# Where a batch's last attention layer is cut between two parts of a pipelined four-layer kernel

## The chip, the core and the metric

The kernel runs on one core of one Trainium2 chip. Its time is the device time of one execution in microseconds (us); lower is better. The engines are TensorE (PE, with its weight loads as PEld), VectorE (DVE), ScalarE (ACT), GpSimd (POOL) and SyncE (SP), which here only issues DMAs.

## The reference

A feature map x of shape (8, 256, 32, 32), float32, goes through four attention layers. With 8 batches, 256 channels and 1024 tokens per batch:

```
x = L0(x)   # q,k,v of 32 channels; softmax(q k) v; projection and residual;
            # then a second, small attention over 128 fixed concepts; residual
x = L1(x)   # q,k of 32 channels, v of 256; softmax over 1024 x 1024 scores; gamma * out + x
x = L2(x)   # group norm; q,k,v of 256 channels, one head; softmax; projection; x + out
x = L3(x)   # group norm; 8 heads of 32 channels; softmax; projection; layer norm; out + x
```

Each softmax is exact: the kernel takes the row maximum of the scores, subtracts it inside the scores' matmul, and takes exp.

## The kernel before, in words

Each batch's work is written as two generators for each engine: a **front** (layers 0, 1 and 2) and a **back** (layer 3). `batches` (line 156) runs them side by side, one front beside one back:

- part "fronts": front(0) beside front(1) and then the head of back(0);
- part "both", six rounds, b = 0 to 5: front(b+2) beside the rest of back(b) and then the head of back(b+1);
- part "backs": the rest of back(6) beside back(7).

In every part each engine follows a written list of turns, `ORDER[part, engine]` (lines 76 to 127): alternating run lengths, the first for the second stream, the next for the first. So the order of instructions on each engine is fixed before the run; engines wait for each other by semaphores. The function `head` (line 148) runs a back until that engine's generator yields the word "head".

Tensors of the fronts have names that begin with fa (batches 0 and 2 to 7) or fb (batch 1), those of the backs with ba (0 to 6) or bb (7).

What a back does, in order: group norm of x (`group_norm`, lines 782 and 1331), q and k of the first four heads (`queries_and_keys(0)`, four projections), v (`values`, line 601), 24 DMAs that stack three float32r parts of q and k in two tensors (`stacks`, line 472), then for u = 0 and u = 1, four heads each:

- **maxima(u)**: 32 tiles. For each, TensorE writes 128 x 1024 scores in PSUM with two matmuls (`max_tile`, line 610) and VectorE reduces them to a row maximum (`maximum`, line 1271). Two pairs of PSUM banks take turns, so tile k waits for the reduction of tile k-2. At the end VectorE turns and rounds the 32 columns (lines 1458 and 1465), and SP writes them as a row beside q (`shift_rows`, line 464);
- **middle(0)**: the four projections for the other four heads;
- **steps(u)**: 16 steps. In each, four score matmuls (line 630), four exps on ScalarE (line 1126), four matmuls with v (line 907), and two adds of the weights on VectorE (line 1435).

Then come the output projection (line 942), the layer norm and the stores. The stacks of u = 1 are issued only when all scores of u = 0 have been made (line 474).

A front has the same kinds of work: layer 0 (eight maxima tiles, 16 small steps, then a chain of small matmuls and VectorE operations for the concepts), layers 1 and 2 (eight maxima tiles and then `chunks`, lines 730, 1018 and 1317: 16 steps of one score and one exp, and two 128 x 512 float32 matmuls with v). In layer 2 a score takes seven matmuls instead of one. GpSimd adds the weights of layers 1 and 2.

In the kernel before, the head of a back ends behind its first maxima: on TensorE behind tile 31 of u = 0 (line 864), on VectorE behind the rounding (line 1466), on SP behind the first `shift_rows` (line 492). On ScalarE it ends behind v in both kernels (line 1142).

Of the kernel before, what the change touches and what calls it, by code (L numbers as in the profile page):

```python
# [1544 lines left out]
```

## Time and profile before

| | us |
|---|---|
| median of 3 runs | 2845.95 (2843.51 to 2847.9) |
| profiled execution: its time | 2845.95 |
| profiled execution: its span | 2843.8 |
| PE busy | 2609.7 (92%) |
| DVE busy | 1860.3 (65%) |
| ACT busy | 1207.4 (42%) |
| POOL busy | 273.1 (10%) |
| mean granted TensorE clock | 0.931 of full speed |

The span runs from the first to the last instruction; the profiled execution's time is 2.15 us more. The two clock levels are 1.00 (2.4 GHz) and 0.50 (1.2 GHz), so a clock of 0.95 in a stretch means that a tenth of it ran at half clock. TensorE's busy time is modelled with the latency of each matmul in it, so it is above the work that the array does; start-to-start times in the timeline tell more.

### The profile page before, as it was taken

How to read it: one execution, taken by the hardware profiler on the slowest of the kernel's cores; microseconds unless marked ns; L12 is line 12 of the kernel's file. 1: busy time of each engine (PE TensorE's matmuls, PEld its weight loads, DVE VectorE, ACT ScalarE, POOL GpSimd, SP SyncE). 2: the span in 40 equal slices, each digit the busy share in tenths (PEclk: the TensorE clock that was granted, in tenths of full speed). 3: DMA queues.
4: the chain of work that ended last, by engine and by line, in shares of the span. 5: the costliest groups of instructions: out<-in, count | busy, mean ns of one | idle time of the engine just before them, and what ended most of it. 6: DMA issues, size and time to landing. Idle time of an engine off the chain costs nothing.

```text
span 2843.8 us, 25566 instructions
## 1 busy us (share of the span) xinstructions
PE 2609.7 (92%) x9636; PEld 1379.6 (49%) x9636; DVE 1860.3 (65%) x1973; ACT 1207.4 (42%) x2073; POOL 273.1 (10%) x138
## 2 busy tenths in 40 slices
PE   7999979989999899998999989998999989978977
PEld 4545644444644456444563545544464445644332
DVE  4533237776577765677566774777657676559986
ACT  3332222626244361634426353362624435232737
POOL 0032110020110202011020201102011020200000
PEclk8999986989999999999999999998999999987989
DMA  2000010100201001010200102011020100122200
GB/s 87 1 0 1 0 45 1 25 21 1 74 1 45 1 30 45 1 45 1 61 14 1 45 1 74 1 23 23 1 74 1 45 1 16 45 45 45 45 1 30
DMA packets 29292, 72.09 MB, mean 25 GB/s; under 512 B 10224, under 2 KB 10416, under 8 KB 28912
## 3 DMA queue, kind: packets, MB, share of 16 engines
q1 hardware_dynamic: 29168, 70.45, 9.9%
q8 instruction: 76, 1.25, 0.2%
q14 instruction: 48, 0.39, 0.0%
HBM read 11.40 MB, written 8.39 MB: 7 GB/s over the span
## 4 chain that ended last, share of the span: by engine, by line
PE 73%; DVE 16%; ACT 4%; issue 3%; SPq 3%; DMA 1%; DVEq 0%; ACTq 0%
PE ps L744 14%; PE ps L630 11%; PE ps L597 11%; PE ps L616 9%; PE ps L907 7%; PE ps L829 6%; DVE fa_nmx L1273 3%; PE ps L605 3%; DVE ba_nmx L1273 3%; SPq L483 2%; PE ps L686 2%; DVE accb L1435 2%; PE ps L815 2%; DVE bb_nmx L1273 1%; PE ps L826 1%
## 5 line engine op out<-in xcount | busy, mean ns | idle before, releaser
L1273 DVE TENSOR_REDUCE ba_nmx<-ps 128x1 f32<-128x1024 f32 x448 | 531.9, 1219 | 205.5 <-PE ps L616 204.1
L1126 ACT ACTIVATE prb<-ps 128x512 f32<-128x512 f32 x896 | 490.4, 600 | 350.0 <-PE ps L630 328.0
L1435 DVE TENSOR_TENSOR accb<-accb,prb 128x1024 f32<-128x1024 f32 x336 | 402.3, 1218 | 121.9 <-ACT prb L1126 121.5
L744 PE MATMUL ps<-pr,h 128*128 128x512 f32 x896 | 433.7, 607 | 0.7
L997 ACT ACTIVATE pr<-ps 128x512 f32<-128x512 f32 x336 | 195.5, 598 | 480.6 <-PE ps L829 270.6
L630 PE MATMUL ps<-qs,ks 97*128 97x512 f32 x896 | 371.1, 490 | 8.7 <-ACT prb L1126 8.6
L616 PE MATMUL ps<-ks,qs 96*128 96x512 f32 x896 | 356.4, 503 | 15.6 <-DMA ks<-part 8.4
L630 PEld LDWEIGHTS ps<-qs,ks 97*128 97x128 f32 x896 | 168.0, 204 | 265.1 <-ACT prb L1126 175.2
L907 PE MATMUL ps<-prb,vb 128*32 128x512 f32 x1792 | 252.6, 637 | 2.3 <-ACT prb L1126 2.2
L616 PEld LDWEIGHTS ps<-ks,qs 96*128 96x128 f32 x896 | 175.3, 203 | 158.5 <-issue 97.1
L1273 DVE TENSOR_REDUCE fa_nmx<-ps 128x1 f32<-128x1024 f32 x168 | 198.7, 1216 | 80.8 <-PE ps L815 56.4
L744 PEld LDWEIGHTS ps<-pr,h 128*128 128x128 f32 x896 | 172.5, 194 | 139.5 <-issue 122.5
L531 POOL TENSOR_TENSOR acc<-pr 128x1024 f32<-128x1024 f32 x28 | 66.4, 2370 | 1718.6 <-ACT pr L997 1513.1
L829 PE MATMUL ps<-q2k 128*128 128x512 f32 x672 | 181.5, 407 | 0.0
L597 PE MATMUL ps<-hb,w 128*128 128x512 f32 x368 | 171.3, 611 | 3.8 <-ACT hb L1049 2.4
L531 POOL TENSOR_TENSOR acc<-acc,pr 128x1024 f32<-128x1024 f32 x56 | 135.9, 2427 | 267.5 <-ACT pr L997 267.5
L829 PEld LDWEIGHTS ps<-q2k 128*128 128x128 f32 x672 | 133.0, 198 | 36.2 <-issue 6.2
L597 PE MATMUL ps<-h,w 128*128 128x512 f32 x272 | 129.3, 602 | 0.5 <-DVE bb_nmx L1273 0.5
L597 PEld LDWEIGHTS ps<-hb,w 128*128 128x128 f32 x368 | 71.3, 196 | 92.5 <-issue 84.9
L1056 ACT ACTIVATE part<-ps,vec 128x512 fp32r<-128x512 f32 x64 | 43.7, 687 | 167.2 <-PE ps L597 156.6
L616 PE MATMUL ps<-ks,q2k 96*128 96x512 f32 x224 | 88.3, 492 | 28.0 <-DVE fa_nmx L1273 21.6
L630 PE MATMUL ps<-q2k,ks 97*128 97x512 f32 x224 | 103.6, 494 | 10.8 <-ACT q2k L985 9.3
(300 smaller groups left out, 3010.0 us busy)
## 6 DMA issues: line engine op xcount, KB each, us to landing
qs<-part SPq DMA_DIRECT2D x168, 128.0 KB, 2.4
ks<-part SPq DMA_DIRECT2D x168, 128.0 KB, 2.4
xm<-in_x SPq DMA_DIRECT2D x8, 1024.0 KB, 5.8
out<-prb SPq DMA_DIRECT2D x28, 256.0 KB, 2.2
q2k<-part SPq DMA_DIRECT2D x48, 128.0 KB, 2.4
w<-in_weights SPq DMA_DIRECT2D x1, 2592.0 KB, 8.7
out<-pr SPq DMA_DIRECT2D x4, 256.0 KB, 2.0
qs<-ba_nmx_r SPq DMA_DIRECT2D x56, 4.0 KB, 1.8
```

The costliest lines, as they stand in the source:

```text
L531: pool.tensor_tensor(o.acc[:], before if jg == 1 else o.acc[:], now, ALU.add).then_inc(o.summed[n].sem, 1)
L597: mm = pe.matmul(o.ps[0:m, bank, :], wcol(name, kt, m0, m), src[:, kt, cols(ic)], start=kt == 0, stop=kt == CH - 1)
L605: mm = pe.matmul(o.ps[:, bank + t // 2, (t % 2) * C:(t % 2 + 1) * C], src[:, kt, tile(4 * half + t)], wcol(name, kt, 0, C), start=kt == 0, ...
L616: mm = pe.matmul(o.ps[:, bank + jc, :], queries[0:STACK, tile(it)], keys[0:STACK, cols(jc)], start=True, stop=True)
L630: return pe.matmul(o.ps[:, bank, :], keys[0:ROW + 1, tile(jt)], queries[0:ROW + 1, cols(ic)], start=True, stop=True)
L744: mm = pe.matmul(o.ps[:, 2 + ch, :], o.v[:, jt, tile(ch)], o.pr[:, t % 4, :], start=jt == 0, stop=jt == NT - 1)
L829: mm = pe.matmul(o.ps[:, bank, :], kpart[:, kt, keys], qpart[:, kt, cols(ic)], start=False, stop=kt == CH - 1 and kpart is o.kl2)
L907: mm = pe.matmul(o.ps[L * g:L * g + L, 2, :], o.vb[:, jt, L * (QUAD * u + g):L * (QUAD * u + g + 1)], weights3(o, s, g), start=jt == 0, st ...
L997: act.activation(o.pr[:, t % 4, :], o.ps[:, bank, :], ACT.Exp).then_inc(o.exped[n].sem, 1)
L1126: act.activation(weights3(o, s, g), o.ps[:, turn3[score_use(s, g) % 3], :], ACT.Exp)\
L1273: dve.tensor_reduce(o.nmx[:, head, it:it + 1], o.ps[:, bank:bank + 2, :], AX.XY, ALU.max, negate=True).then_inc(o.max_sb[n].sem, 1)
L1435: dve.tensor_tensor(o.sums[pair], o.pairs[(s - 1) % 2][pair] if j == 1 else o.sums[pair], o.pairs[s % 2][pair], ALU.add).then_inc(done.sem, 1)
```

## The change

The head of a back ends earlier. On TensorE it now ends behind the second half of v and on VectorE behind taking that half; on SP it ends behind the first stacks, ahead of the first `shift_rows`. The 32 maxima tiles of u = 0, their rounding and the row's DMAs thereby move from the end of one part to the start of the next: from "fronts" to the first round of "both" for batch 0, from one round to the next for batches 1 to 5, and from the last round to "backs" for batch 6. Of the 15 lists of turns 13 are new (all but POOL's of "backs" and SP's of "both"); no instruction is added, removed or made another size.

```diff
@@ the table ORDER: all lists are new, two lines as an example
     ("fronts", "SP"): (
-        8,),
+        7,),
...
@@ SP
                 def back(b):
                     for u in range(CH):
                         yield from stacks(b, u)
-                        yield from shift_rows(b, u)
                         if u == 0:
                             yield "head"
+                        yield from shift_rows(b, u)
@@ TensorE
                         values("v3", o.hb, 2 * half, half).then_inc(o.v_ps[3].sem, 1)
-                        yield
+                        yield "head" if half else None
...
                             max_tile(b, 3, QUAD * NT * u + k, o.queries[:, g, :], o.keys[:, g, :], it, 2 * (k % 2))
-                            yield "head" if u == 0 and k == QUAD * NT - 1 else None
+                            yield
@@ VectorE
                     take_values(b, 3, 1, o.vb, 2)
-                    yield
+                    yield "head"
...
                         dve.tensor_copy(o.nmx_r[:], o.nmx_t[:]).then_inc(o.max_r[3].sem, 1)
-                        yield None if u else "head"
+                        yield
```

The new lists of turns are not the old ones with 32 turns moved; they interleave the two streams otherwise. Two places show it. Line numbers of the changed kernel are four higher from line 492 on.

**The start of a middle round on VectorE.** L1273 (L1277 after) is a maximum, fa_nmx of the front's layer 0 and ba_nmx of the back's u = 0; part is the low half of a back projection; accb is a back step's add; pr, q2k, ks, vgo belong to layer 0. Before:

```order
L1268 SCALAR_TENSOR_TENSOR part<-ps,vec,part 128x512 x2
L1375 COPY pr<-ps 32x1024
L1262 TENSOR_TENSOR q2k<-ps,q2k 32x1024
L1262 TENSOR_TENSOR ks<-ps,ks 32x1024
L1379 COPY vgo<-ps 128x8x32
L1268 SCALAR_TENSOR_TENSOR part<-ps,vec,part 128x512
L1273 TENSOR_REDUCE fa_nmx<-ps 128x1 x2
L1268 SCALAR_TENSOR_TENSOR part<-ps,vec,part 128x512
L1273 TENSOR_REDUCE fa_nmx<-ps 128x1 x5
L1435 TENSOR_TENSOR accb<-prb 128x1024
L1273 TENSOR_REDUCE fa_nmx<-ps 128x1
L1278 CAST fa_nmx_r<-fa_nmx 128x8
```

After:

```order
L1266 TENSOR_TENSOR ks<-ps,ks 32x1024
L1277 TENSOR_REDUCE ba_nmx<-ps 128x1
L1383 COPY vgo<-ps 128x8x32
L1277 TENSOR_REDUCE fa_nmx<-ps 128x1
L1277 TENSOR_REDUCE ba_nmx<-ps 128x1
L1277 TENSOR_REDUCE fa_nmx<-ps 128x1 x4
L1277 TENSOR_REDUCE ba_nmx<-ps 128x1
L1277 TENSOR_REDUCE fa_nmx<-ps 128x1 x2
L1277 TENSOR_REDUCE ba_nmx<-ps 128x1 x2
L1277 TENSOR_REDUCE fa_nmx<-ps 128x1
L1282 CAST fa_nmx_r<-fa_nmx 128x8
L1277 TENSOR_REDUCE ba_nmx<-ps 128x1 x24
```

The back's 32 maxima (3 of them just ahead of the piece shown) stand among and behind the eight of layer 0, where before the low parts (part) and the first adds (accb) stood; these now come behind the last maximum.

**From layer 1's last sum to layer 2's first projections on TensorE.** L616 (L620) are maxima tiles of u = 1, two matmuls each; L751 (L755) is layer 1's last sum of weights; fa_gn_mv and fa_gn_var are the group norm of the front's layer 2; L597 on h is layer 2's projection; L630 and L907 on qs and prb are the back's steps of u = 1. Before:

```order
L751 MATMUL ps<-acc,ones 128x512
L616 MATMUL ps<-ks,qs 128x512 x2
L786 MATMUL ps<-fa_gn_mv,cst 128x2
L630 MATMUL ps<-qs,ks 128x512 x3
L790 MATMUL ps<-fa_gn_var,cst 128x2
L630 MATMUL ps<-qs,ks 128x512 x3
L907 MATMUL ps<-prb,vb 32x512 x4
L630 MATMUL ps<-qs,ks 128x512 x4
L907 MATMUL ps<-prb,vb 32x512 x4
L630 MATMUL ps<-qs,ks 128x512 x3
L597 MATMUL ps<-h,w 128x512 x2
```

After:

```order
L755 MATMUL ps<-acc,ones 128x512
L620 MATMUL ps<-ks,qs 128x512 x26
L790 MATMUL ps<-fa_gn_mv,cst 128x2
L794 MATMUL ps<-fa_gn_var,cst 128x2
L601 MATMUL ps<-h,w 128x512 x2
L634 MATMUL ps<-qs,ks 128x512 x5
L601 MATMUL ps<-h,w 128x512 x4
L634 MATMUL ps<-qs,ks 128x512
L911 MATMUL ps<-prb,vb 32x512 x4
L634 MATMUL ps<-qs,ks 128x512 x3
L601 MATMUL ps<-h,w 128x512 x2
```

Before, one maxima tile is left behind the sum, and steps of the back stand between and behind the group norm's two matmuls; after, 13 tiles are left, and the first projection follows the group norm with no step ahead of it.

## Rows read from the trace of the kernel before

**Rows 1.** The page's first part: busy time of each engine over the span.
```profile
PE 2609.7 (92%) x9636; PEld 1379.6 (49%) x9636; DVE 1860.3 (65%) x1973; ACT 1207.4 (42%) x2073; POOL 273.1 (10%) x138
...
```

**Rows 2.** Busy time by stretch: the five stretches of one middle round.
```profile
core 0: us, PE busy (x) PEld busy (x) DVE busy (x) ACT busy (x) POOL busy (x), PEclk, DMA share, GB/s
1142.00:1248.50 106.50, 97.75 (x419) 45.35 (x417) 77.10 (x78) 63.91 (x108) 0.00 (x0) 0.95 0.11 25
1248.50:1300.00 51.50, 50.70 (x145) 28.45 (x146) 38.80 (x35) 12.32 (x22) 17.26 (x8) 0.94 0.05 12
1300.00:1319.30 19.30, 12.30 (x38) 5.75 (x37) 13.25 (x25) 8.82 (x18) 0.00 (x0) 0.66 0.01 2
1319.30:1394.30 75.00, 71.06 (x308) 34.52 (x306) 50.76 (x52) 47.50 (x84) 0.00 (x0) 1.00 0.02 8
1394.30:1479.90 85.60, 85.41 (x294) 56.30 (x295) 51.07 (x57) 18.44 (x30) 16.73 (x8) 0.98 0.22 56
```

**Rows 3.** Timeline of TensorE (start us, us, what), layer 2's chunks.
```profile
start us, us, engine line op out<-in xcount [idle before <-releaser]
1094.64 1.57 PE L829 MATMUL ps<-q2k 128*128 128x512 f32 x6
1096.05 0.64 PE L616 MATMUL ps<-ks,qs 96*128 96x512 f32 x2
1096.53 1.88 PE L744 MATMUL ps<-pr,h 128*128 128x512 f32 x4
...
1099.40 1.53 PE L829 MATMUL ps<-q2k 128*128 128x512 f32 x6
```

**Rows 4.** Timeline of VectorE, layer 1's maxima at the full clock.
```profile
...
1237.18 8.04 DVE L1273 TENSOR_REDUCE fa_nmx<-ps 128x1 f32<-128x1024 f32 x7
...
```

**Rows 5.** Busy time by stretch: the first round's start and the last part.
```profile
421.60:461.40 39.80, 36.60 (x63) 16.19 (x64) 35.70 (x31) 0.00 (x0) 0.00 (x0) 0.50 0.00 0
461.40:572.90 111.50, 101.18 (x418) 46.66 (x417) 76.58 (x75) 61.76 (x104) 0.00 (x0) 0.91 0.11 24
2494.00:2550.00 56.00, 41.91 (x135) 22.28 (x134) 27.06 (x40) 19.47 (x35) 0.00 (x0) 0.82 0.25 57
2550.00:2750.00 200.00, 177.11 (x732) 76.83 (x731) 187.30 (x172) 99.57 (x187) 0.00 (x0) 0.88 0.14 32
2750.00:2844.00 94.00, 70.81 (x294) 25.73 (x293) 58.66 (x61) 61.70 (x111) 0.00 (x0) 0.92 0.06 23
```

**Rows 6.** Timeline of VectorE, batch 0's maxima alone at half clock.
```profile
...
430.57 2.36 DVE L1273 TENSOR_REDUCE ba_nmx<-ps 128x1 f32<-128x1024 f32 x2 [0.18 <-PE ps L616]
433.12 1.23 DVE L1273 TENSOR_REDUCE ba_nmx<-ps 128x1 f32<-128x1024 f32 x1 [0.19 <-PE ps L616]
```

**Rows 7.** Timeline, start of a middle round: TensorE, then VectorE.
```profile
...
1141.89 1.02 PE L751 MATMUL ps<-acc,ones 128*128 128x512 f32 x2
1142.75 3.60 PE L597 MATMUL ps<-hb,w 128*128 128x512 f32 x8
...
1153.15 0.68 PE L660 MATMUL ps<-cst,pr 32*128 32x32 f32 x8
...
1154.63 0.43 DVE L1379 COPY vgo<-ps 128x256 f32<-128x256 f32 x1
...
```

**Rows 8.** Timeline of TensorE, the back's steps beside layer 2's projections.
```profile
...
1325.44 1.07 PE L907 MATMUL ps<-prb,vb 128*32 128x512 f32 x8
...
1329.28 1.07 PE L907 MATMUL ps<-prb,vb 128*32 128x512 f32 x8
```

**Rows 9.** Timeline of SP's queue, the stacks of the back's second round.
```profile
...
1235.10 7.51 SPq L483 DMA_DIRECT2D qs<-part  x12
1242.66 7.59 SPq L483 DMA_DIRECT2D ks<-part  x12
```

**Rows 10.** Timeline, from layer 1's last sum to layer 2's projection.
```profile
...
1299.60 1.02 PE L751 MATMUL ps<-acc,ones 128*128 128x512 f32 x2
...
1305.11 2.46 DVE L1336 BATCH_NORM_STATS2 fa_gn_bst<-xm 128x6 f32<-128x512 f32 x4
...
1308.08 0.56 PE L786 MATMUL ps<-fa_gn_mv,cst 128*128 128x2 f32 x2 [7.00 <-DVE fa_gn_mv L1341]
...
```

**Rows 11.** Groups of instructions of VectorE over one round (1197 to 1537).
```profile
...
L1435 DVE TENSOR_TENSOR accb<-accb,prb 128x1024 f32<-128x1024 f32 x49 | 58.9, 1219 | 20.5 <-ACT prb L1126 20.5
...
```

More of the change, by code:

```diff
@@ L77 @@
     ("fronts", "PE"): (
[4 rows of a table removed]
[4 rows of a table added]
     ("both", "PE"): (
[12 rows of a table removed]
[13 rows of a table added]
     ("fronts", "ACT"): (
-        4, 4, 10, 1, 1, 1, 2, 2, 2, 1, 2, 1, 1, 1, 1, 11, 2, 3, 4, 4, 20, 2, 1, 1, 2, 3, 1, 2, 2, 1, 2, 1, 3, 4,
-        3, 4, 1, 5, 2, 2, 1, 1, 5, 3, 1, 1, 2, 2, 3, 2, 3, 1, 3, 4, 3, 19, 8,),
+        0, 4, 4, 10, 1, 2, 2, 3, 1, 2, 1, 2, 14, 2, 2, 4, 4, 2, 1, 1, 1, 1, 7, 2, 4, 1, 1, 1, 9, 5, 1, 1, 1, 1,
+        2, 1, 1, 3, 1, 1, 2, 3, 4, 12, 13, 2, 1, 1, 1, 1, 4, 4, 2, 4, 1, 6, 1, 5, 8,),
     ("both", "ACT"): (
-        2, 3, 1, 1, 12, 1, 2, 2, 2, 2, 1, 2, 3, 2, 2, 1, 1, 2, 2, 1, 2, 5, 2, 1, 13, 1, 3, 1, 15, 3, 2, 1, 9,
-        23, 2, 1, 2, 1, 5, 1, 10, 1, 2, 1, 6, 1, 2, 1, 5, 1, 2, 1, 2, 1, 9, 1, 5, 1, 28, 1, 2, 1, 2, 1, 1, 1, 4,
-        1, 1, 18,),
+        0, 23, 10, 1, 4, 1, 15, 2, 1, 1, 4, 1, 37, 1, 1, 5, 1, 1, 1, 19, 2, 1, 7, 1, 2, 2, 2, 1, 1, 1, 12, 1, 2,
+        1, 5, 1, 43, 2, 4, 2, 1, 1, 3, 1, 5, 5, 1, 12,),
     ("backs", "ACT"): (
-        8, 74, 69, 2, 1, 5, 1, 1, 2, 2, 1, 62, 2, 1, 1, 1, 3, 2, 2, 1, 2, 2, 7, 1, 8, 1, 6, 1, 51,),
[3 rows of a table added]
     ("fronts", "DVE"): (
-        4, 1, 2, 1, 6, 10, 5, 3, 3, 2, 6, 3, 2, 4, 4, 1, 1, 1, 2, 8, 3, 1, 29, 2, 2, 1, 2, 1, 2, 28, 1, 1, 2, 3,
-        1, 3, 1, 1, 1, 1, 3, 1, 1, 4, 50,),
+        0, 4, 1, 2, 1, 2, 1, 1, 2, 3, 7, 5, 3, 3, 2, 6, 3, 2, 4, 4, 2, 1, 3, 1, 3, 1, 25, 3, 1, 1, 2, 1, 2, 2,
+        2, 10, 1, 3, 1, 3, 1, 1, 1, 2, 2, 1, 3, 11, 4, 1, 3, 2, 2, 1, 1, 4, 16,),
     ("both", "DVE"): (
[3 rows of a table removed]
[3 rows of a table added]
     ("backs", "DVE"): (
[3 rows of a table removed]
[5 rows of a table added]
     ("fronts", "POOL"): (
-        8, 8, 8, 3, 1, 5,),
+        1, 1, 3, 1, 4, 6, 6, 1, 1, 1, 1, 6, 1,),
     ("both", "POOL"): (
-        0, 7, 1, 9,),
+        0, 6, 1, 10,),
     ("backs", "POOL"): (
@@ L125 @@
     ("backs", "SP"): (
-        6, 6, 1, 1, 9, 2, 1,),
+        6, 7, 8, 1, 1, 1, 1, 1, 1,),
 }
```

48 rows, old and new, of the table ORDER are left out of this document.

## The prediction

> **What bounds the kernel now.** I read the page first: TensorE is busy for 92% of the span, no other engine for more than 65% [rows 1]. Then one middle round of 338 us, cut at the marks that the waits and the timeline show [rows 2]: S1 (106.5 us), where the back's 16 steps of u = 0 run beside layer 0, with the front's layer 1 projections and maxima at its end; S2 (51.5), layer 1's chunks with the 32 maxima tiles of u = 1 woven in; S3 (19.3), from layer 1's last sum to layer 2's first projection; S4 (75.0), layer 2's projections and maxima beside the steps of u = 1, and the back's end; S5 (85.6), layer 2's chunks with the next batch's projections and its 32 tiles of u = 0. The reader is to see that S2 and S5 have TensorE busy for 98 to 100% and the others not: S3 holds a 7.00 us wait and runs at a clock of 0.66 [rows 2, 10]. The 38 us of maxima on VectorE in S5 stand beside TensorE work that needs VectorE for little else (51.07 busy of 85.60). So the two heavy parts of TensorE each hide one set of maxima. The timeline prices the pieces. A step of layer 2's chunks takes 4.76 us (1094.64 to 1099.40) with three tiles in it, and a tile of two matmuls 0.47 (1096.05 to 1096.53) [rows 3]; a maximum on VectorE follows the last after 1.15 us (8.04 for seven) [rows 4], or after 1.27 when batch 0's tiles run alone at half clock (433.12 less 430.57, for two) [rows 6]; a projection takes 1.73 (10.4 us for six) [rows 7]; a step of the back 2.1 (3.84 less one projection) [rows 8].
>
> **The change part by part.** Work is the same; what counts is which engine a stretch waits for once the tiles of u = 0 stand at the start of a round.
>
> S5 loses 32 tiles, 32 x 0.47 = 15.0 us of TensorE. It was full, so it goes to 70.6. Exps and GpSimd's sums, which have 3.35 us for each step, stay hidden (ACT busy 18.44, POOL 16.73 of 85.6 [rows 2]). That is -15.0; bounds -16 and -12.
>
> S1 is cut in two. First the tiles. From layer 2's last sum at 1141.89 to layer 0's copy at 1154.63 the chain of sum, inverse, residual, projection, high and low parts takes 12.7 us [rows 7], and only four back tiles fit into it (the order has three and one ahead of that copy). Before, four back projections filled TensorE there; now two tiles do. Behind it VectorE has 8 + 28 = 36 maxima, 36 x 1.15 = 41.4, with the copy 0.4: 54.5 us. TensorE has 0.47 to do for each 1.15 at first, and where batch 0's tiles ran alone like that, the clock stood at 0.50 for 39.8 us [rows 5]. I take 1.27 for the first half and 1.5 us for layer 0's small matmuls at half clock: 58. Then the steps of u = 0 with what is left of layer 0 and layer 1's start. TensorE: 16 x 2.1 = 34, six projections 10.4, v of layer 1 and layer 0's last four matmuls, in columns six projections more, 10.4, eight tiles 3.8, layer 0's chain, sums and shift about 5: 64. VectorE: 28 adds of 1.2 = 34 [rows 11], eight maxima 9.2, and some 17 for low parts, transposes, residuals and copies: 60. Two engines that near to each other, tied by the exps (ScalarE was busy for 63.91 in the old S1 [rows 2]), will not reach the larger sum; S1 before had a loss of more than a tenth. I add 6: 70. S1 is 128 instead of 106.5: +21.5; bounds 54.5 + 64 (+12) and 60 + 76 (+30).
>
> S2. The tiles of u = 1 now start behind nine steps of layer 1 instead of three, since the steps of u = 0 end later and the stacks take SP 15.1 us (7.51 and 7.59) [rows 9]. 19 tiles are left in it: 16 x 1.96 (a score and as many columns as one projection) = 31.4, tiles 8.9, sum and first exp 2, waits 2.7: 45, -6.5; bounds -8 and -3.
>
> S3. 13 tiles now stand behind layer 1's last sum instead of one. VectorE does 12 or 13 maxima at 1.15 to 1.27 (15.5), the last four operations of the chunk (some 2.8) and the statistics (2.46 [rows 10] and a short one): 21 us until TensorE can take the mean, where it was 8.5 (1299.60 to 1308.08). The chain from there to the projection is mean, four small VectorE operations, variance, two on ScalarE, three on VectorE and the scaled x, about 6 bare. So 27 instead of 19.3, +7.7; and the three steps of the back that were done in the old stretch are not done, since their row comes behind the 13 tiles. They fall to S4: +6, and +3 for a start at half clock, as at 1308; -4 because four of layer 2's tiles are woven in earlier and the end has shorter waits. S4 +5. Bounds for both together +3 and +21.
>
> Sum of a middle round: -15.0 + 21.5 - 6.5 + 7.7 + 5 = +12.7, to 351. There are five full ones (from the first layer 1 chunk on): +63.5.
>
> The start. Before, batch 0's tiles run alone from 421.6 to 461.4 (39.8), and the first round's S1 takes 111.5 to 572.9 [rows 5]. Now TensorE's first two tiles wait for the same stacks at 421.6, and from there it is the new S1, 57 + 70 = 127 instead of 151.3: -24; bounds -34 and -12. The reordered rest of "fronts" I take at nothing (bounds -6 and +6): TensorE is its bound both ways.
>
> The last round has S2 to S5 behind that: -6.5 + 7.7 + 5 - 15 = -8.8.
>
> "backs". From the last sum at about 2494 to the end VectorE is busy 27.06 + 187.30 + 58.66 = 273.0 of 350 us [rows 5]. It gets 32 maxima, 37 us: 310. The new order puts batch 6's maxima beside batch 7's group norm, where VectorE idled 29 of 56 us, and runs the last steps of both batches side by side, where 35 of 94 us were idle. It adds two waits: batch 7's stacks behind batch 6's maxima (about 5), and batch 6's second stacks, 15.1 us with 3.7 of TensorE work ahead of the next tile (11); the order keeps batch 7's scores behind them. 310 + 16 + a tail of 32 = 358: +8; bounds -15 and +35.
>
> Total: 63.5 - 24 - 8.8 + 8 = +38.7. The profiled execution's span is 2843.8 and its time 2845.95, equal to the median, so the sum needs no shift: 2885 us.
>
> A page speaks against this change as well: the Trainium skill, Perfetto Trace Analysis, section Identifying Performance Opportunities, Optimization Strategy, says that where the most contended engine changes over time, interleaving those regimes may help. By that rule the new order, which takes the VectorE-heavy maxima out of the TensorE-heavy chunks, is slower; the trace agrees in that S5 was at 85.41 of 85.60 with both in it [rows 2].
>
> On the clock: batch 0's tiles ran at 0.50, the lower level, with TensorE waiting only 0.2 us before each [rows 5, 6]. The Trainium skill, TensorE: Matmul & The Clock Gate, section Loop structure matters more than you think, has a VectorE copy between matmuls leave the clock up; this trace differs for tiles that alternate with reductions. By the page the first half of S1's tiles would take some 2 us less in a round, 10 in all: 2875.
>
> **The rivals.**
> (a) Faster, on the other side. The lists weave the two streams so well that only the forced parts are paid: S1 at its lower bound, because layer 1's maxima, which ran alone with TensorE at 12.5 us for 4.7 of work just ahead of 1248.5, are now hidden behind steps (+12.5), S3 and S4 +5, S2 -6.5, S5 -15: -4 in a round. Then -20 - 30 - 16 + 3 = -63: 2783; halfway to my sum it is 2834. For it: VectorE is never full in a round (231 of 338). Against it: it is full in the first 55 us of the new one. It decides from +5 us in a round downward: 5 x 5 - 24 - 9 + 8 = 0.
> (b) No change: TensorE's work is the bound, the same in both, and the stalls only move: +5 in a round, 2846. For it: 92% busy. Against it: that busy time has latencies in it, and S1, S3 have real waits.
> (c) Much slower: in the tile part of S1 the half clock holds through layer 0's scores and sums. There 18 tiles, 16 scores and eight pairs of matmuls are 20 us at the full clock, just what 18 maxima take (20.7); at half clock TensorE is the bound with up to 40. Ten of that more in each round, and S3's slow start 3 more: +25, 5 x 25 - 18 - 2 + 15 = 120: 2966. For it: [rows 6]. Against it: with work beside each tile TensorE would be nearly always busy, and in S3 the clock came back while the steps ran.
>
> **How the numbers follow.** Forecast 0.63 (own range 2858 to 2925), (a) 0.17, (b) 0.08, (c) 0.12. Within 0.2% (5.7 us) is what a measurement of this kernel can't tell from no change. Of (a) a third lies just below that, and the range goes down to 2833 for it and up to 2932 for the near part of (c), which leaves some 0.2 out. Faster 0.17, same 0.08, slower 0.75.
>
> **What would show it.** S5 at 70 to 72 us with TensorE full; VectorE nearly full for 40 us at the start of each round with TensorE's clock at 0.5 in part of it; a wait of TensorE for VectorE of 12 us or more ahead of layer 2's group norm; batch 0's tiles no longer alone from 421 to 461; a middle round of 345 to 358. It is wrong if a round takes under 343, if S1 stays under 120, or if "backs" moves by more than 30 either way.

## The result

The changed kernel takes 2929.23 us (median of 4 runs, 2924.70 to 2931.28), the kernel before beside it 2846.14 (2843.51 to 2847.9): a ratio of 1.029, 95% interval 1.0272 to 1.0308, so 83 us slower. The forecast had the direction, and the range (2833 to 2932) holds the time, but the likeliest time was 2885: less than half of the loss.

The profiled execution took 2927.05 us with a span of 2924.9, 81.1 more than the one before. The page's first part, which answers to [rows 1]:

```profile
PE 2673.6 (91%) x9636; PEld 1380.7 (47%) x9636; DVE 1857.2 (63%) x1973; ACT 1210.1 (41%) x2073; POOL 270.2 (9%) x138
```

The same 9636 matmuls kept TensorE busy for 64 us longer, and VectorE for no longer. The busy time by stretch of a middle round, cut at the same marks as [rows 2] (S1 to S5):

```profile
core 0: us, PE busy (x) PEld busy (x) DVE busy (x) ACT busy (x) POOL busy (x), PEclk, DMA share, GB/s
1139.10:1273.10 134.00, 121.80 (x475) 59.10 (x473) 111.71 (x108) 62.98 (x105) 0.00 (x0) 0.91 0.01 2
1273.10:1316.30 43.20, 42.68 (x133) 22.63 (x130) 27.71 (x24) 13.34 (x24) 16.70 (x8) 1.00 0.31 70
1316.30:1341.60 25.30, 15.11 (x33) 6.75 (x31) 23.25 (x35) 3.73 (x7) 0.00 (x0) 0.64 0.00 0
1341.60:1422.20 80.60, 79.46 (x337) 38.06 (x337) 50.81 (x50) 50.81 (x90) 0.00 (x0) 0.96 0.00 1
1422.20:1490.70 68.50, 68.50 (x232) 43.25 (x232) 17.17 (x30) 20.46 (x34) 16.79 (x8) 1.00 0.30 77
```

S5 shrank and S1 and S3 grew, as forecast. The last column but two is the granted clock: S1 ran at 0.91 instead of 0.95, S3 at 0.64. Over the round TensorE is busy for 327.6 us against 317.2 before (the same sum over [rows 2]), and idle for 24.0 against 20.7. So of the 13.5 us by which a round grew, 10 are TensorE's own matmuls taking longer and 3 are waits.

S1 from close by, the changed kernel above and the kernel before below, in steps of 12, 12, 12 and 25 us from layer 2's last sum:

```profile
1139.10:1151.10 12.00, 7.96 (x29) 4.00 (x27) 8.77 (x10) 6.28 (x8) 0.00 (x0) 1.00 0.00 0
1151.10:1163.10 12.00, 9.50 (x19) 5.44 (x20) 11.79 (x12) 0.00 (x0) 0.00 (x0) 0.57 0.00 1
1163.10:1175.10 12.00, 10.01 (x30) 6.27 (x28) 9.87 (x10) 3.30 (x5) 0.00 (x0) 0.58 0.00 0
1175.10:1200.10 25.00, 23.11 (x84) 10.32 (x82) 22.52 (x20) 7.92 (x14) 0.00 (x0) 1.00 0.00 1
```

```profile
1141.90:1153.90 12.00, 11.92 (x35) 5.31 (x33) 7.66 (x12) 7.56 (x11) 0.00 (x0) 1.00 0.01 1
1153.90:1165.90 12.00, 10.15 (x33) 6.16 (x34) 11.44 (x12) 5.30 (x10) 0.00 (x0) 0.72 0.00 0
1165.90:1177.90 12.00, 11.25 (x59) 4.72 (x59) 8.08 (x9) 9.89 (x19) 0.00 (x0) 1.00 0.01 1
1177.90:1202.90 25.00, 24.79 (x124) 9.39 (x122) 14.14 (x13) 18.29 (x36) 0.00 (x0) 1.00 0.00 1
```

VectorE is nearly full at 1151 to 1163 with TensorE at half clock, as the prediction said it would be. Weighted with the clock, TensorE did 8.0 + 5.4 + 5.8 = 19.2 us of full-speed work in the first 36 us, before 11.9 + 7.3 + 11.3 = 30.5. Both engines look loaded there, and it is on which of them S1 waits for that my reasoning went wrong, as the experiments show.

Two more places. In S3 TensorE walks through 13 tiles, each behind a maximum, up to layer 2's mean, and in the last part it waits for batch 6's stacks:

```profile
1316.28 1.02 PE L755 MATMUL ps<-acc,ones 128*128 128x512 f32 x2
...
1333.56 1.22 PE L620 MATMUL ps<-ks,qs 96*128 96x512 f32 x2 [0.51 <-DVE ba_nmx L1277]
1335.28 1.22 PE L620 MATMUL ps<-ks,qs 96*128 96x512 f32 x2 [0.50 <-DVE ba_nmx L1277]
1336.78 0.59 PE L790 MATMUL ps<-fa_gn_mv,cst 128*128 128x2 f32 x2 [0.28 <-DVE fa_gn_mv L1345]
...
2687.69 1.06 PE L923 MATMUL ps<-accb,ones 128*32 128x512 f32 x8
2700.91 2.07 PE L620 MATMUL ps<-ks,qs 96*128 96x512 f32 x4 [12.16 <-DMA ks<-part]
```

The one wait of 7.00 us in [rows 10] became ten short ones, which together are no longer (6.5 us up to the mean). What is longer is the stretch from the sum to the mean, 20.5 us (1316.28 to 1336.78) instead of 8.5: between the waits TensorE now does 13 tiles, the later ones at 1.2 us each with the clock down. The wait of 12.16 us is the one the prediction priced at 11.

### The profile page after: what moved, and what is told of

It reads as the page before. It is cut to its first block, busy times and chain, and to the rows that moved or that the text cites. A ratio compares the mean times of both kernels' runs of the same rounds, so it can differ in the third digit from the quotient of the medians.

```text
span 2924.9 us, 25567 instructions
## 1 busy us (share of the span) xinstructions
PE 2673.6 (91%) x9636; PEld 1380.7 (47%) x9636; DVE 1857.2 (63%) x1973; ACT 1210.1 (41%) x2073; POOL 270.2 (9%) x138
## 4 chain that ended last, share of the span: by engine, by line
PE 74%; DVE 18%; ACT 4%; issue 2%; SPq 1%; DMA 0%; DVEq 0%; ACTq 0%
PE ps L748 15%; PE ps L601 12%; PE ps L634 11%; PE ps L911 7%; PE ps L620 7%; DVE ba_nmx L1277 6%; PE ps L833 6%; PE ps L609 5%; DVE fa_nmx L1277 3%; PE ps L690 2%; PE ps L819 2%; ACT prb L1130 2%; DVE bb_nmx L1277 1%; DVE accb L1439 1%; PE ps L830 1%
## 5 line engine op out<-in xcount | busy, mean ns | idle before, releaser
L1277 DVE TENSOR_REDUCE ba_nmx<-ps 128x1 f32<-128x1024 f32 x448 | 529.9, 1216 | 96.8 <-PE ps L620 94.4
L620 PE MATMUL ps<-ks,qs 96*128 96x512 f32 x896 | 374.6, 524 | 84.4 <-DVE ba_nmx L1277 64.1
L748 PE MATMUL ps<-pr,h 128*128 128x512 f32 x896 | 421.3, 595 | 1.6 <-ACT tmp L1029 1.0
L1439 DVE TENSOR_TENSOR accb<-accb,prb 128x1024 f32<-128x1024 f32 x336 | 394.0, 1217 | 14.8 <-ACT prb L1130 14.2
L634 PE MATMUL ps<-qs,ks 97*128 97x512 f32 x896 | 354.4, 471 | 13.9 <-ACT prb L1130 13.3
L620 PEld LDWEIGHTS ps<-ks,qs 96*128 96x128 f32 x896 | 182.3, 227 | 266.3 <-DVE ba_nmx L1277 185.6
L634 PEld LDWEIGHTS ps<-qs,ks 97*128 97x128 f32 x896 | 161.6, 194 | 266.0 <-ACT prb L1130 201.0
L911 PE MATMUL ps<-prb,vb 128*32 128x512 f32 x1792 | 241.2, 611 | 2.9 <-ACT prb L1130 2.2
L535 POOL TENSOR_TENSOR acc<-pr 128x1024 f32<-128x1024 f32 x28 | 66.4, 2370 | 1766.8 <-ACT pr L1001 1608.3
L1277 DVE TENSOR_REDUCE fa_nmx<-ps 128x1 f32<-128x1024 f32 x168 | 199.8, 1216 | 43.6 <-PE ps L819 37.6
L1326 DVE TENSOR_TENSOR tmp<-tmp,rden 128x512 f32<-128x512 f32 x56 | 49.8, 909 | 271.4 <-ACT rden L1013 271.4
L601 PE MATMUL ps<-hb,w 128*128 128x512 f32 x368 | 179.2, 634 | 13.5 <-DVE ba_nmx L1277 9.2
L833 PE MATMUL ps<-q2k 128*128 128x512 f32 x672 | 173.2, 393 | 0.0
L601 PE MATMUL ps<-h,w 128*128 128x512 f32 x272 | 139.1, 644 | 14.7 <-ACT h L1053 14.7
L833 PEld LDWEIGHTS ps<-q2k 128*128 128x128 f32 x672 | 126.9, 189 | 42.2 <-issue 16.3
L601 PEld LDWEIGHTS ps<-hb,w 128*128 128x128 f32 x368 | 73.4, 203 | 104.8 <-issue 85.3
L634 PE MATMUL ps<-q2k,ks 97*128 97x512 f32 x224 | 119.7, 561 | 1.0 <-ACT pr L1001 0.8
L620 PE MATMUL ps<-ks,q2k 96*128 96x512 f32 x224 | 99.0, 539 | 22.7 <-DVE ks L1266 11.9
```

Source lines behind the costliest of these rows:

```text
L535: pool.tensor_tensor(o.acc[:], before if jg == 1 else o.acc[:], now, ALU.add).then_inc(o.summed[n].sem, 1)
L601: mm = pe.matmul(o.ps[0:m, bank, :], wcol(name, kt, m0, m), src[:, kt, cols(ic)], start=kt == 0, stop=kt == CH - 1)
L620: mm = pe.matmul(o.ps[:, bank + jc, :], queries[0:STACK, tile(it)], keys[0:STACK, cols(jc)], start=True, stop=True)
L634: return pe.matmul(o.ps[:, bank, :], keys[0:ROW + 1, tile(jt)], queries[0:ROW + 1, cols(ic)], start=True, stop=True)
L748: mm = pe.matmul(o.ps[:, 2 + ch, :], o.v[:, jt, tile(ch)], o.pr[:, t % 4, :], start=jt == 0, stop=jt == NT - 1)
L833: mm = pe.matmul(o.ps[:, bank, :], kpart[:, kt, keys], qpart[:, kt, cols(ic)], start=False, stop=kt == CH - 1 and kpart is o.kl2)
```

## The experiments

Where the 81.1 us of the two traces lie, by the marks named in the prediction: the fronts end at 398.6 instead of 386.4 (+12.2), the first S1 is 171.6 from there instead of 186.5 (-14.9), five rounds take 1757.6 instead of 1690.8 (+66.8), the last S2 to S5 217.6 instead of 229.9 (-12.3), the backs, from the last sum to the end, 379.5 instead of 350.2 (+29.3). A short name such as e1 stands for a run from here on; a trace is of one execution, a time the median of several.

**The fronts alone (e1).** Lists of "fronts" of before, without their last turns of the second stream:

```diff
     ("fronts", "DVE"): (
-        0, 4, 1, 2, 1, 2, 1, 1, 2, 3, 7, 5,
+        4, 1, 2, 1, 6, 10, 5, 3, 3, 2, 6, 3,
...
+        1, 1, 4, 16,),
```

> The changed kernel with the five lists of "fronts" taken from the kernel before (without their last 32 turns on TensorE, 34 on VectorE and one on SyncE, which are the tiles of u = 0 and their shift). Everything from "both" on is the changed kernel's. Theory A: the 12.2 us by which the fronts end later (398.6 instead of 386.4) are a loss of the new order alone, which weaves layer 0 of the two batches the other way round; taking the old order back gives them back: 2929 - 12 = 2917 us, with layer 2's last sum at 386 to 387 and the first S1 still near 135. Theory B: the later end is the price of something that the new start needs (a batch 0 that is further ahead), and the first S1 grows by what the fronts save: 2927 to 2931, with S1 near 147.

2912.89 us (2910.18 to 2916.48), ratio 1.024 (1.0224 to 1.0256): 16.3 less. The fronts end at 386.8, and the first S1 takes 168.9 from there instead of 171.6, so nothing is given back. The fronts end at 386.4 to 389.2 in the eight traces with the old lists and at 397.9 to 405.1 in the ten with the new, so the 12.2 us of the two traces are near the low end. The same 40 us of layer 0 and 1, in the changed kernel and then with the old lists:

```profile
120.00:160.00 40.00, 35.23 (x107) 21.26 (x107) 23.46 (x24) 9.76 (x12) 0.00 (x0) 0.83 0.00 0
```

```profile
120.00:160.00 40.00, 39.03 (x131) 23.56 (x130) 21.06 (x19) 13.62 (x19) 8.34 (x4) 1.00 0.00 1
```

The new weave leaves TensorE 4.8 us of waits there, and the granted clock is 0.83 instead of 1.00. Over the whole fronts TensorE is busy for 367.1 us against 358.5 and idle for 31.5 against 27.9: most of the 12 us are matmuls that take longer, the rest are waits. Theory A holds.

**Tiles over the stacks' wait in the backs (e2).** The last nine tiles of batch 7 stand behind batch 6's last sum:

```diff
     ("backs", "PE"): (
...
-        2, 1, 1, 2, 2, 1, 1, 1, 4, 2, 3, 1, 1, 1,
+        2, 1, 39, 13, 2, 4, 1, 1, 1, 5, 1, 4, 1, 7,
```

> The changed kernel with one stretch of the lists of "backs" altered: the last nine tiles of u = 0 of batch 7 and its four projections come behind batch 6's last sum of u = 0 on TensorE, and their ten or eleven maxima behind batch 6's adds on VectorE, so that they stand beside the 15 us in which SyncE brings batch 6's stacks of u = 1. Theory A: both the 12.2 us wait of TensorE at 2700.9 and VectorE's nine maxima ahead of it are on the path, so that the steps end up to 10 us earlier and the wait is filled: 2929 - 10 = 2919 us (2915 to 2923), the wait under 5 us. Theory B: the path in the backs is the sum of VectorE's work, and its idle time there was covered by ScalarE's exps, which come no faster: 2926 to 2931, the adds end no earlier, and the wait only changes its place.

2921.97 us (2919.68 to 2922.54), ratio 1.027 (1.0256 to 1.0284): 7.3 less, and 371.9 instead of 379.5 from the last sum to the end. No wait on a DMA of over 1 us is left between 2640 and 2720. Theory A, at three quarters of its price.

**The new backs against the old ones with the tiles alone (e10).** The lists of "backs" of before, with batch 6's 32 tiles ahead:

```diff
     ("backs", "PE"): (
-        0, 9, 1, 4, 1, 6, 1, 2, 1, 2,
+        0, 34, 2, 1, 6, 1, 2, 7, 1, 3,
```

> The changed kernel with the lists of "backs" taken from the kernel before, batch 6's tiles of u = 0 with their maxima and shift put ahead of them. Theory A: the new order of the backs is worth having, though the backs became 29 us longer: with the old one batch 6's tiles run alone (40 us), 2929 + 10 = 2939 us (2934 to 2946). Theory B: the new order is itself the loss in the backs (its two waits for stacks), and the old one with the tiles alone is no slower: 2915 to 2930.

2939.21 us (2936.14 to 2944.89), ratio 1.0334 (1.0315 to 1.0352): 10 more, the backs 390.6. Theory A: the new order of the backs is worth 10 us and yet leaves +29.

**The cut alone (e8).** All lists of before, the tiles' turns moved from the end of a part to the start of the next:

```diff
     ("both", "DVE"): (
-        3, 3, 1, 2, 1, 4, 1, 2, 2, 1, 25, 1,
+        36, 4, 1, 2, 1, 5, 1, 1, 11, 1, 1, 2,
```

> The changed kernel's earlier cut with the lists of before: the turns of the 32 tiles, the 32 maxima with their two last operations and the shift are taken from the end of a part and put ahead of the next part's first turn, and nothing else is reordered. Theory A: the tiles of every batch then run alone at the start of a round, as batch 0's did before (39.8 us), and layer 2's chunks lose 15: a round of 338 + 24.8 = 362.8 instead of 351.5, backs 350 + 40 = 390; 2846 + 5 x 24.8 - 15 + 40 = 2995 us (2975 to 3010). Then the new lists won back some 11 us of each round. Theory B: the new lists do no good, since VectorE's 37 us are on the path wherever they stand at the start of a round: a round of 350 to 353, 2925 to 2945.

3026.18 us (3025.39 to 3026.88), ratio 1.0638 (1.062 to 1.0656), 31 above theory A's 2995 and 16 above its range. A round takes 368.5, S1 155.0:

```profile
1158.90:1171.00 12.10, 7.38 (x17) 3.46 (x15) 9.27 (x10) 2.21 (x4) 0.00 (x0) 0.74 0.00 0
1171.00:1207.00 36.00, 32.44 (x55) 13.72 (x54) 31.37 (x29) 0.00 (x0) 0.00 (x0) 0.50 0.00 1
```

As in [rows 5] (0.50 for 39.8 us), the tiles that run alone here are at a clock of 0.50, for 36 us. Of the 30.5 us that the cut costs a round, the new lists won back 17. Theory A had the tiles' 36 to 40 us but not the first line: in the 12 us behind the sum TensorE was busy for 11.92 before and is for 7.38 here, since the back's work that filled them now comes behind the tiles.

**Half of VectorE's work on the tiles of u = 0**, in the changed kernel (e3a) and in the kernel before (e3b):

```diff
+                    wide = 1 if n == 3 and count < QUAD * NT else 2
-                    dve.tensor_reduce(o.nmx[:, head, it:it + 1], o.ps[:, bank:bank + 2, :], AX.XY, ALU.max,
+                    dve.tensor_reduce(o.nmx[:, head, it:it + 1], o.ps[:, bank:bank + wide, :], AX.XY, ALU.max,
```

> The changed kernel, in which the 32 maxima of u = 0 of layer 3 in each batch read only one of a tile's two banks (128x512 instead of 128x1024; it leaves out the maximum over the other half of the keys, which only shifts the exponent). TensorE's work is the same, VectorE has some 32 x 0.55 = 18 us less for a batch. Theory A: the start of a round waits for VectorE. 28 maxima stand in its tile part, so S1 falls by about 15 us, from 134 to 119, and a round from 351.5 to 336; the first S1 falls as much, the backs by 10 or more: 2929 - 5 x 15 - 15 - 10 = 2829 us (2810 to 2845). Theory B: TensorE, at the granted clock of 0.57 in that part, is the limit there: S1 falls by less than 5, and the kernel stays above 2895.

> The same edit in the kernel before, where these maxima stand in layer 2's chunks, which are full of TensorE's work. Theory A: nothing in the rounds (338 us, S5 still 85 to 86), about -12 where batch 0's tiles run alone (421.6 to 461.4: 1.27 us a tile, not under TensorE's own 0.94 at half clock) and -5 to -15 in the backs: 2826 us (2815 to 2836). So the distance between the two kernels, 83 us, goes to under 20. Theory B: S5 too waits for VectorE at times, and the rounds fall by 3 us or more each: under 2810.

The kernel before went as theory A says: 2829.44 us (2828.87 to 2830.9), ratio 0.9946, rounds unchanged, S1 of the first round 177.9 instead of 186.5, backs 343.5 instead of 350.2. The changed kernel did not: 2871.81 (2870.01 to 2881.24), ratio 1.0101 (1.008 to 1.0123), far above theory A's 2829, though below theory B's 2895 as well. A steady S1 is 131.0 instead of 134.0. The trace is of the execution of 2881.24; its first full round has an S1 of 129.3, and if the other four had it too, the time would be 7 us nearer to the median (an estimate). So S1 fell by 3 to 4.7 us, against the 15 of theory A. Its S1, split at layer 0's shift (L627), the changed kernel first:

```profile
1139.10:1167.80 28.70, 20.18 (x54) 10.61 (x52) 25.22 (x26) 6.28 (x8) 0.00 (x0) 0.74 0.00 1
1167.80:1273.10 105.30, 101.62 (x422) 48.49 (x422) 86.48 (x83) 56.70 (x97) 0.00 (x0) 0.96 0.01 2
```

```profile
1129.00:1156.50 27.50, 21.61 (x54) 11.20 (x52) 21.13 (x26) 6.27 (x8) 0.00 (x0) 0.72 0.00 1
1156.50:1260.00 103.50, 100.99 (x422) 48.62 (x422) 74.52 (x83) 56.69 (x97) 0.00 (x0) 0.96 0.01 2
```

Behind the shift VectorE had 12 us less to do, and the stretch is 1.8 us shorter: TensorE is busy for 101 of it either way. So VectorE, though it was busy for 22.5 of the 25 us from 1175, is not what S1 waits for behind the shift. My theory fell here, in its reason though not in its size. The backs are another matter: 357.0 instead of 379.5. VectorE is busy for 32.5 us less in them (276.2 against 308.7, 64 shorter maxima), and 22.5 of these come off the time. There VectorE is on the path for most of its work.

**Is it the clock?** Some matmuls done twice, or three times, so that TensorE waits less. FILL names the doubled tiles: the first six of u = 0 and two of layer 0 in e4a and in e4b, which has the shorter maxima of e3a too; 19 and all eight in e4c:

```diff
-                    for jc in range(IC):
+                    for jc in 2 * list(range(IC)) if (n, count) in FILL else range(IC):
...
-                    for jt in range(NT):
+                    for jt in 3 * list(range(NT)):
```

> The changed kernel, in which TensorE does some matmuls twice at the start of each round, where it waits: both matmuls of the first six tiles of u = 0 and of layer 0's first two, and layer 0's eight small transposes three times (same values into the same places). That fills most of its waits between layer 2's last sum and the first layer 0 tile, some 14 us later, about where its matmuls became slower (0.37 us each at 1146.0, 0.61 at 1153.8). Theory C: a round's 13.5 us are 10.2 us of TensorE's own time at the lower clock and 3.3 of idle, and the fall of the clock comes from those waits; yet with full maxima VectorE's 21.66 us of 24 (1151 to 1175) allow at most 2 to 3 us a round: 2929 - 5 x 2 = 2917 us (2910 to 2927) with a clock of 0.8 or more in 1151 to 1175. Theory D: the clock falls all the same, since in what follows TensorE has 0.47 us of work for each 1.15 of VectorE: 2927 to 2935, the clock still at 0.57.

> The same doubled matmuls, and in addition the maxima of u = 0 read one bank only, as in the run that gave 2872 us; it leaves out the maximum over the other half of the keys. There S1 fell by 3 us only and the clock was still 0.57 in the stretch behind the first 12 us. Theory C: VectorE and the half clock are two limits side by side, and with both lifted the first 24 us shrink by 9: S1 from 131 to 122, 2872 - 6 x 9 = 2818 us (2805 to 2835). Theory D: the clock falls later in the stretch all the same, since the maxima still leave TensorE waiting between tiles: S1 128 to 132, 2860 to 2880. Theory E: neither is the limit, the steps behind them are (ScalarE's exps), and S1 stays at 131 with the clock up.

> The changed kernel with full maxima; both matmuls of the first 19 tiles of u = 0 and of all eight of layer 0 are done twice, and layer 0's small transposes three times: 0.94 us of TensorE at the full clock for each 1.15 of VectorE. Theory C: the clock stays up in 1151 to 1175, shift and scores of layer 0 take half the time, VectorE is the limit: S1 down by 1 to 3 in spite of 25 more tile times: 2912 to 2925. Theory D: the clock falls all the same, and at half clock each doubled tile takes 1.9 us against 1.15: S1 up by 13 or more, 2929 + 6 x 15 = 3019 (2990 to 3040).

e4a: 2943.19 us (ratio 1.0342). e4b: 2884.26 (1.0143). e4c: 2950.05 (1.0365). All three lie outside theory C. In e4a the clock fell all the same (0.58, then 0.50), which is theory D, with a time 8 us above its range. In e4c it stayed up but for 0.72 in the first of the rows below, much as theory C has it, but S1 is 3.4 us longer (137.4), and the time lies between the ranges of C and D:

```profile
1161.40:1173.40 12.00, 10.75 (x39) 7.87 (x37) 9.66 (x10) 0.00 (x0) 0.00 (x0) 0.72 0.00 1
1173.40:1185.40 12.00, 9.96 (x45) 7.19 (x44) 10.82 (x11) 2.10 (x3) 0.00 (x0) 1.00 0.00 0
1185.40:1210.40 25.00, 25.00 (x98) 12.56 (x96) 19.37 (x17) 9.12 (x16) 0.00 (x0) 1.00 0.00 1
```

In e4b the clock was 0.86 and 0.72 in the second and third 12 us, where e3a had 0.64 and 0.51. The shift comes at 26.0 to 28.3 against 25.6 to 27.5 in e3a, and S1 is 128.6 to 131.9 against 129.3 to 131.0: nearest to theory E, though 2884 us is above the ranges of C and D. So a higher clock ahead of the shift won nothing that these runs can show. They don't price the clock by itself, since each raises it with work that TensorE has to do too.

**TensorE work added behind the shift (e17), and maxima taken out from before it (e12).**

```diff
+                    for jc in 2 * list(range(IC)) if n == 3 and 20 <= count < 28 else range(IC):
```

> The changed kernel, in which the two matmuls of eight tiles of u = 0 (k = 20 to 27), which stand among layer 0's scores and sums some 45 to 57 us behind layer 2's last sum, are done twice: 8 x 0.47 = 3.8 us more of TensorE in a batch, and nothing more of VectorE. Theory F: TensorE is the limit there: S1 134 to 137.5, a round +3.5, seven sets that count: 2929 + 24 = 2953 us (2947 to 2958). Theory V: VectorE's maxima are: S1 up by under 1.5, 2930 to 2938.

```diff
     ("both", "DVE"): (
-        3, 3, 1, 2, 1, 4, 1, 2, 2, 1, 25, 1,
+        3, 3, 1, 9, 29, 1, 2, 2, 3, 2, 4, 5,
```

> The changed kernel with two short stretches of the lists of "both" altered: on TensorE the tiles k = 5 to 8 of u = 0, and on VectorE the maxima k = 4 to 7, stand behind layer 0's eight tiles and their shift instead of among them. Theory F: TensorE is the limit of S1 from layer 0's shift on (105 us from there to layer 1's first score), and the 28.7 us ahead of the shift are set by layer 0's own chain with VectorE's maxima of both streams; four or five maxima fewer in it bring the shift 4 to 5 us earlier, the moved tiles cost TensorE 2 us behind it: S1 134 to 131.5, 2929 - 6 x 2.5 = 2914 us (2908 to 2921). Theory V: VectorE's 40 maxima of the first 61 us are the limit, in whatever order: S1 133 to 135, 2925 to 2932.

e17: 2954.00 us (2953.00 to 2957.56), ratio 1.0376 (1.0362 to 1.039), the 25 us of theory F. e12: 2947.23 (2945.25 to 2953.78), ratio 1.0354: 18 more, where theory F had 15 less and theory V nothing. To read them one has to look at when the clock came back. I take the first of layer 0's scores (L634) that took under 0.5 us, and count from layer 2's last sum, as for the shift (L627) and the end of the tiles. It varies from round to round of one kernel:

| kernel, round at | shift | clock back | tiles end (L601 on hb) | S1 |
|---|---|---|---|---|
| changed, 1139.1 | 28.7 | 34.0 | 61.4 | 134.0 |
| changed, 787.6 | 28.7 | 38.2 | 62.9 | 133.9 |
| half maxima u = 0, 1129.0 | 27.5 | 36.8 | 60.0 | 131.0 |
| refilled and half maxima, 1131.5 | 27.0 | 33.6 | 58.8 | 129.8 |
| doubled behind shift, 1151.3 | 28.7 | 38.2 | 66.4 | 137.4 |
| layer 0's maxima first, 1143.8 | 25.0 | 39.0 | 63.7 | 136.4 |

With the clock back at the same time (38.2), 3.8 us more of TensorE work make the tiles end 3.5 later, and 12 us less of VectorE's shortened the stretch by 1.8: behind the shift TensorE sets the pace. In e12 the shift is 3.7 us earlier in the round of the table (2.0 in three of the five), but the first tiles behind it wait for the moved maxima, one by one:

```profile
1170.60 2.01 PE L620 MATMUL ps<-ks,qs 96*128 96x512 f32 x4
1173.08 2.35 PE L620 MATMUL ps<-ks,qs 96*128 96x512 f32 x4 [0.47 <-DVE ba_nmx L1277]
1175.62 2.35 PE L620 MATMUL ps<-ks,qs 96*128 96x512 f32 x4 [0.19 <-DVE ba_nmx L1277]
1177.77 1.06 PE L634 MATMUL ps<-q2k,ks 97*128 97x512 f32 x2
```

Their order gained nothing. The clock came back at 38.6 to 41.4, where the changed kernel has 34.0 to 38.2, and S1 is 136.4 to 138.1. From the tiles' end to layer 1's first score all of these kernels take 71.0 to 72.7 us.

**Half of VectorE's work on the tiles of u = 1 (e7).** The same edit as above with `count >= QUAD * NT`.

> The changed kernel, in which the 32 maxima of u = 1 of layer 3 read one of a tile's two banks; it leaves out the maximum over the other half of the keys. 13 of them stand behind layer 1's last sum. Theory A: the wait for layer 2's mean is VectorE's, as forecast: 13 x 0.55 = 7 us less in S3, from 25.4 to 18.5, S2 as before (it is full of TensorE's work), S4 the same: six rounds 42 us, and 5 to 10 in the backs, where batch 7's and 6's maxima of u = 1 stand close: 2929 - 50 = 2879 us (2868 to 2890). Theory B: S3 is bound by TensorE at its lower clock and by the chain of small operations, as the tile part of S1 turned out: S3 down by 3 or less, 2900 or more.

2884.3 us (2880.29 to 2885.96), ratio 1.0134 (1.0114 to 1.0153). S3 is 19.6 instead of 25.4, the backs 357.4. S1 is 136.5 though nothing in it was changed (clock back at 39.9), which takes 2.5 a round away again. S3 does wait for VectorE: theory A, 5.8 us of the 7, and a time in its range.

**All repairs together, and the kernel that mixes the two.** e13 joins three edits above; e5 builds on the kernel before:

```diff
-        finish(merged("both", engine, front(b + 2), chain(last[b], head(last[b + 1]))))
+        finish(merged("both" if b else "first", engine, front(b + 2), chain(last[b], head(last[b + 1]))))
...
+                        yield "head" if half and b == 0 else None
```

> The changed kernel with the lists of "fronts" of before, the nine tiles of batch 7 over batch 6's stacks, and layer 0's maxima first. If the three are independent, 2929 - 16 - 7 - 15 = 2891 us by theory F and 2906 by theory V. By both the cut itself stays slower than the kernel before by 45 us or more (ratio 1.015 to 1.021).

> The kernel before, with the head of the back cut short for batch 0 alone, the tiles of the other batches staying in the chunks of layer 2. Its first round has the changed kernel's order up to the start of layer 2's chunks and from there the order of before; fronts, the other rounds and the backs are those of before. Theory A: the terms of the two traces add up. Batch 0's tiles are no longer alone: first S1 135.5 instead of 151.2 (-15.7), S2 -7.9, S3 +5.7, S4 +5.4, the rest 0: 2846 - 12.5 = 2833.5 us (2831 to 2837), faster than both kernels. Theory B: what the first round saves comes back, since its S5 then has to carry 32 tiles and its own late steps: 2843 to 2848.

> As the run before, but the first round leaves the changed kernel's order earlier, at the third score of layer 1's chunks, and has the order of before from there, so that 29 of its 32 tiles of u = 1 are in S2 again. Theory A: S1 135.5 to 138 instead of 151.2, S2 to S5 as before the change: 2846 - 14 = 2832 us (2829 to 2836), some 2 us below the run before. Theory B: the tiles of u = 1 wait in S2 for their stacks (SyncE needs 15.1 us behind the last score of u = 0, which now comes just ahead of layer 1's chunks) with layer 1 queued behind them, some 10 us: 2842, and the run before is the better one.

> The mixed kernel that gave 2836.6 us (head cut short for batch 0 alone, order of before from layer 2's chunks of the first round on), with layer 0's maxima first in its first round. Theory F: another 2 to 3 us less, 2834 us. Theory V: 2836 to 2837. Either way faster than before by 0.3 to 0.4%.

e13: 2921.74 us (2915.49 to 2924.24), ratio 1.0253 (1.0238 to 1.0269), above both forecasts, since e12's edit costs time. Against that stands 2929 - 16 - 7 + 18 = 2924 with the measured price of e12, so the three nearly add up, and without e12's edit it would be some 2906, 60 above the kernel before (an estimate from the other runs).

e5_mix_s5: 2836.61 us (2835.41 to 2840.88, 9 runs), ratio 0.9972 (0.9962 to 0.9982): 0.28% faster than the kernel before, with an interval clear of 1, and in the range of theory A. e18 adds nothing (2839.86, ratio 0.9973). In e5_mix_s5 the first S1 takes 169.1 instead of 186.5, with batch 0's tiles at a mean clock of 0.64 and not alone [rows 5]; S2 gives 7.8, S3 and S4 take 5.7 and about 10 back:

```profile
421.00:461.00 40.00, 32.43 (x85) 18.73 (x86) 30.73 (x28) 8.56 (x11) 0.00 (x0) 0.64 0.02 4
```

e5_mix_s2: 2841.44 us (2837.69 to 2842.31), ratio 0.9984: theory B. Its S2 takes 58.1 us with the wait below in it, and its first S1 is 4.6 us longer than in e5_mix_s5, which neither theory had:

```profile
573.30 2.08 PE L638 MATMUL ps<-ks,qs 96*128 96x512 f32 x4 [4.78 <-DMA ks<-part]
```

## Why the prediction was right, and where it was wrong

- **The middle round**: forecast +12.7, measured +13.5; five of them +63.5 against +66.8. S5 68.5 (forecast 70.6), S2 43.2 (45), S3 25.3 (27), S4 80.6 (80), S1 134.0 (128, with 136.5 as its upper bound). The misses of S1 (+6) and of the others (-5.0 together) cancel, which is luck; within S1 it is 61.4 for the tiles (58) and 72.6 for the steps (70).
- **The reason for S1 was wrong, and its size came out near by luck.** The step "VectorE has 36 maxima ... 54.5 us" made VectorE the limit of the whole tile part. It is so up to layer 0's shift at best (25.2 busy of 28.7). Behind the shift TensorE is: halving the maxima won 1.8 us of 105.3 (e3a), adding 3.8 us of matmuls cost 3.5 (e17). The number came out near since 18 tiles with layer 0's 16 scores and sums take TensorE what the maxima take VectorE, a tie that the prediction itself names under (c) and did not use. What the new S1 has to make up for is TensorE's work of the first 36 us, 19.2 instead of 30.5 at full speed. Of the 11.3 us between them 5.8 are waits (TensorE busy for 27.5 instead of 33.3 us of the 36), the rest is the clock; no run gives back the one without changing the other. One reading of [rows 2] behind the 6 us that were added is loose: the old S1 had TensorE idle for 8.75 us of 106.5, 8%, and loses more than a tenth only if its clock of 0.95 is counted in.
- **The fronts, taken at nothing (bounds -6 and +6)**: +12.2 in the trace, 16.3 by e1, outside the bounds. "TensorE is its bound both ways" supposed that a stretch in which TensorE is the bound stays so in another order. The new weave opened waits (3.7 us more over the fronts), and at a clock of 0.93 instead of 0.95 the matmuls took 8.5 us longer.
- **The backs, forecast +8 (310 + 16 + 32 = 358)**: 379.5, half of the whole miss. VectorE's busy time came out as worked out, 308.7 us over the end part; the 11 us wait for stacks was 12.16. The mis-sized term is VectorE's idle time: 16 for two waits and 32 for the tail in the sum, 70.8 in the trace. Outside the tail it is 49 instead of 16, while the tail has less than forecast. VectorE idles 9.3 of 55 us at first, 24.7 of 100 up to 2700 (the wait included), 4.3 of 20 and 11.5 of 130 behind it, 21.6 in the tail:

```profile
2545.00:2600.00 55.00, 45.42 (x120) 25.69 (x118) 45.69 (x54) 7.68 (x12) 0.00 (x0) 0.75 0.26 58
2600.00:2700.00 100.00, 78.59 (x304) 33.10 (x304) 75.33 (x72) 40.63 (x74) 0.00 (x0) 0.88 0.14 32
2700.00:2720.00 20.00, 17.38 (x65) 8.92 (x66) 15.68 (x16) 12.09 (x22) 0.00 (x0) 0.69 0.03 5
2720.00:2850.00 130.00, 113.99 (x449) 49.57 (x452) 118.54 (x108) 60.30 (x113) 0.00 (x0) 0.83 0.11 25
2850.00:2925.00 75.00, 63.77 (x291) 23.72 (x283) 53.44 (x56) 60.31 (x112) 0.00 (x0) 0.95 0.08 29
```

  The longest of these waits, below, is that for the stacks, which TensorE and ScalarE wait for too; e2 filled it and won 7.6 us of the backs. The others behind 2550 are of 5.5 us at most, and why the order leaves them was not tested:

```profile
2701.67 2.72 DVE L1272 SCALAR_TENSOR_TENSOR part<-ps,vec,part 128x512 fp32r<-128x512 f32 x4 [10.70 <-ACT part L1060]
```

- **The first S1**: forecast -24, measured -14.9 from the fronts' end. It is the same S1 as in the rounds, 135.5 behind its stacks where 127 was forecast.
- **The last round's rest**: forecast -8.8, measured -12.3.
- **The two pages.** The kernel that takes TensorE-heavy chunks and VectorE-heavy maxima apart became slower, and the one that only weaves batch 0's lone tiles into layer 0 became faster. This agrees with the Trainium skill, Perfetto Trace Analysis, section Optimization Strategy, by which interleaving such regimes may help. In S1's tile part the clock was 0.57. The prediction set such a clock against the Trainium skill, TensorE: Matmul & The Clock Gate, section Loop structure matters more than you think. The page's case is another, though: there the next matmuls follow at once beside the copy, while here each tile waits for a reduction. So the trace does not contradict the page.
- **The signs to look for**: the clock of 0.57 in part of the tile part, batch 0's tiles no longer alone and a round of 345 to 358 came. S5 was full, but at 68.5 us shorter than the 70 to 72. The wait of 12 us or more ahead of layer 2's group norm did not come as such: TensorE waited for 6.5 us there, and the way to the group norm grew by 12 us with the tiles in between. The backs moved by 29.3, just inside the 30 that were to show the prediction wrong. Rival (c) didn't: the clock was back 34 to 38 us behind the sum, amid layer 0's first scores. Rival (a) didn't either: its S1 at the lower bound is 118.5, and the shortest in any run on the changed kernel is 128.6 (e4b).

The three misses of one sign (12 fronts, 21 backs, 9 first S1) with 3.3 in the rounds and -3.5 in the last make the 42 us between 2885 and the profiled 2927. So the steps that failed are two terms of the sum, the fronts at nothing and VectorE's idle time in the backs, and with a smaller share the first S1. Why S1 lasts 136.5 us in e7 instead of 134, with none of its work changed, stays open. Its clock came back at 39.9 instead of 34.0 to 38.2, but between 34.0 and 38.2 the length did not change (134.0 and 133.9), so the clock is not shown to be the cause.

## What to carry over

Two engines can both look full in a stretch, and only one is waited for: take work from each in turn before naming a bound. When work moves from a stretch that one engine fills to one that another engine fills, count what the first engine gets done in its new place, weighted with its clock. And when a change brings new orders for every part, price the weave of the parts it need not touch as well: here the fronts, which keep their work but for the tiles, took 12 us (16 by e1) of the 83. The backs' 29 us are not a fault of their new order, which is 10 us better than the old one (e10); the tiles that moved there cost them. The part of the change that pays, batch 0's tiles that used to run alone, was worth 0.3% without the rest.
